# A token sum of the first pair moved from VectorE to POOL

**Profiler page.** The page is one execution under the profiler, slowest core; times in us unless marked ns, Lnnn a source line. Parts: engine busy times, 40 slices in busy tenths (PEclk is TensorE's granted clock), DMA queues, the critical chain, the costliest instruction groups (busy, mean ns, idle before and its releaser), DMA issues.

```text
span 688.2 us, 10357 instructions
## 1 busy us (share of the span) xinstructions
PE 680.9 (99%) x3616; PEld 563.5 (82%) x3616; DVE 492.8 (72%) x751; ACT 277.3 (40%) x477; POOL 333.9 (49%) x310
## 2 busy tenths in 40 slices
PE   8999999999999999999999999999999999999997
PEld 7778888888888888788888888888888888888886
DVE  6795365667688568778654376878797688969884
ACT  4578744344343434345455422224042313341340
POOL 4678679596878969782000013324140404134543
PEclk9999999999999999999999999999999999999999
DMA  6169997997848767461688975749585965724683
GB/s 236 55 216 345 325 308 260 312 394 262 304 142 287 241 247 269 174 224 35 213 299 290 305 233 161 250 135 365 160 311 170 379 215 171 261 76 150 248 311 148
DMA packets 99027, 163.25 MB, mean 237 GB/s; under 512 B 9888, under 2 KB 47008, under 8 KB 96160
## 3 DMA queue, kind: packets, MB, share of 16 engines
q1 hardware_dynamic: 98976, 162.58, 68.3%
HBM read 94.12 MB, written 68.43 MB: 236 GB/s over the span
## 4 chain that ended last, share of the span: by engine, by line
PE 92%; DVE 5%; issue 1%; ACT 1%; DMA 1%; SPq 0%; POOL 0%; DVEq 0%; ACTq 0%; POOLq 0%
PE bank L1637 29%; PE bank L1639 29%; PE bank L1638 29%; PE bank L1847 2%; PE bank L1764 1%; PE bank L1856 1%; PE bank L1776 1%; DVE hb L1410 1%; DMA raw<-in_w_v 1%; DVE hb L1351 1%; PE bank L1690 1%; DVE xt_lo L1276 1%; DVE xt_lo L1531 0%; DVE rb L1199 0%; PE bank L1654 0%
## 5 line engine op out<-in xcount | busy, mean ns | idle before, releaser
L1637 PE MATMUL bank<-xt_hi,wop_hi 128*128 128x512 f32 x352 | 137.8, 392 | 0.4 <-DVE xt_lo L1276 0.2
L1639 PE MATMUL bank<-xt_hi,wop_lo 128*128 128x512 f32 x352 | 137.1, 389 | 0.0
L1638 PE MATMUL bank<-xt_lo,wop_hi 128*128 128x512 f32 x352 | 137.0, 389 | 0.0
L1637 PE MATMUL bank<-xb_hi,wop_hi 128*128 128x512 f32 x272 | 107.1, 394 | 0.0
L1639 PE MATMUL bank<-xb_hi,wop_lo 128*128 128x512 f32 x272 | 106.0, 390 | 0.0
L1638 PE MATMUL bank<-xb_lo,wop_hi 128*128 128x512 f32 x272 | 105.9, 389 | 0.0
L741 POOL TENSOR_TENSOR hb<-hb 128x512 f32<-128x512 f32 x7 | 11.3, 1614 | 178.0 <-DVE hb L1433 178.0
L1063 ACT ACTIVATE h_hi<-hb 128x512 fp32r<-128x512 f32 x57 | 34.3, 631 | 126.2 <-DVE hb L1410 125.2
L1637 PEld LDWEIGHTS bank<-xt_hi,wop_hi 128*128 128x128 f32 x352 | 66.1, 188 | 15.1 <-DVE u L1334 1.1
L1637 PE MATMUL bank<-h_hi,wd 128*128 128x512 f32 x200 | 78.2, 391 | 0.1
L1639 PE MATMUL bank<-h_hi,wd 128*128 128x512 f32 x200 | 77.9, 389 | 0.0
(11 more groups left out here) (158 smaller groups left out, 1269.2 us busy)
## 6 DMA issues: line engine op xcount, KB each, us to landing
ops_dram<-wop_hi SPq DMA_DIRECT2D x60, 256.0 KB, 4.6
ops_dram<-wop_lo SPq DMA_DIRECT2D x60, 256.0 KB, 4.6
wop_hi<-ops_dram SPq DMA_DIRECT2D x60, 256.0 KB, 3.6
wop_lo<-ops_dram SPq DMA_DIRECT2D x60, 256.0 KB, 4.6
raw<-in_w_in SPq DMA_DIRECT2D x20, 512.0 KB, 4.2
wd<-seven_dram SPq DMA_DIRECT2D x7, 896.0 KB, 6.0
raw_down<-in_w_down SPq DMA_DIRECT2D x8, 512.0 KB, 5.4
q_dram<-rb SPq DMA_DIRECT2D x4, 1024.0 KB, 6.9
```

The source lines that it names most:

```text
L1637: pe.matmul(out, w[0], a[0], start=first, stop=False, skip_group_check=onto)
L1638: pe.matmul(out, w[0], a[1], start=False, stop=False, skip_group_check=onto)
L1639: return pe.matmul(out, w[1], a[0], start=False, stop=last, skip_group_check=onto)
```

**Timings so far.**

| | before |
|---|---|
| median of 3 runs | 690.42 us |
| profiled execution, its own time | 689.98 us |
| its span in the trace | 688.2 us |
| TensorE matmul (PE) busy | 680.9 us, 99% |
| VectorE (DVE) busy | 492.8 us, 72% |
| ScalarE (ACT) busy | 277.3 us, 40% |
| POOL (GpSimd) busy | 333.9 us, 49% |
| mean granted TensorE clock | 0.999 |

**Task.**

```python
x = L0_attn_x                              # (1, 2048, 512), float32
xn = _layernorm(x, axis=-1)
# attention
q = k = xn @ Wqk + bqk
v = silu(xn @ Wv + bv)
u = silu(xn @ Wu + bu)
q, k, v = elu(heads(q)), elu(heads(k)), heads(v)       # 16 heads of 32
kv = einsum('bhnd,bhne->bhde', k, v)
s = (u * layernorm(q @ kv, ln_g, ln_b)) @ Wo + bo
# gated feed-forward, 2048 hidden
g = silu((silu(xn @ w_gate.T) * (xn @ w_up.T)) @ w_down.T)
out = x + s * g
```

**Change tried.** In the first pair, T4's sum is issued by POOL, between the weight sums of group K0+1 and the last low part of group K0's weights. VectorE no longer makes it; after T3's low part it makes T1's. ScalarE's high part of T4 waits for POOL's count. The other lines adapt the counts of the two semaphores, also for the second pair, whose operations stay where they are.

```diff
@@ POOL @@
             def token_sum_fourth():
 
                 b21 = two(ra, 1)
-                pool.wait_ge(t_sum_dve, 6)
+                pool.wait_ge(t_sum_dve, 5)
                 pool.tensor_tensor(two(rb, T4), b21, two(rb, T2), ALU.subtract).then_inc(t_sum_pool, 1)
@@
             weight_sums(group(0, K0 + 1))
+            pool.wait_ge(x_copied, copied(0, NB - 1))
+            pool.wait_ge(t_sum_dve, 2)
+            pool.tensor_tensor(two(rb, T4), two(ra, 1), two(rb, T2), ALU.subtract).then_inc(t_sum_pool, 1)
             weight_los(group(0, K0), range(3, 4))
             weight_los(group(0, K0 + 1))
@@ ScalarE, t_his @@
                     if op == T2:
-                        act.wait_ge(t_sum_dve, (2, 6)[p])
+                        act.wait_ge(t_sum_dve, (2, 5)[p])
                     if op == T3 and p == 0:
                         act.wait_ge(t_sum_dve, 3)
                     if op == T3 and p == 1:
+                        act.wait_ge(t_sum_pool, 2)
+                    if op == T4 and p == 0:
                         act.wait_ge(t_sum_pool, 1)
-                    if op == T4 and p == 0:
-                        act.wait_ge(t_sum_dve, 4)
                     if op == T4 and p == 1:
-                        act.wait_ge(t_sum_pool, 2)
+                        act.wait_ge(t_sum_pool, 3)
@@ VectorE @@
-                    dve.wait_ge(t_sum_dve, 5)
+                    dve.wait_ge(t_sum_dve, 4)
                     dve.tensor_tensor(two(rb, T2), b22, two(rb, T1), ALU.subtract).then_inc(t_sum_dve, 1)
@@
             token_sums_at_start()
             t_los(0, range(0, 2))
-            dve.wait_ge(t_sum_dve, 2)
-            dve.tensor_tensor(two(rb, T4), two(ra, 1), two(rb, T2), ALU.subtract).then_inc(t_sum_dve, 1)
             t_los(0, range(2, 3))
@@
                 x_op_los(3)
-                dve.wait_ge(t_sum_pool, 2)
+                dve.wait_ge(t_sum_pool, 3)
```

**Outcome.** The kernel needs nearly the same time, 0.28% more.

The changed kernel takes 692.9 us (median of 6 runs, 692.07 to 693.56), beside 690.4 us for the kernel before (6 runs, 689.7 to 691.21): a ratio of 1.0028, 95% interval 1.0015 to 1.0042, so 1.0 to 2.9 us slower. The medians themselves lie 2.5 us apart, a quotient of 1.0036, which is inside that interval. The forecast was 690.3 us, with 689.7 to 691.0 us as its range.

What follows compares the result with a forecast made beforehand. The prediction took TensorE to bound the kernel; weighing its 0.37 us stall against overlap delays, a change between -0.3 and +0.2 us, it summed 690.42 - 0.1 = 690.3 us, 8 times in 10 within 689.7 to 691.0.

Steps and rivals of the forecast that it cites:

- what the relief is worth: Before the fourth product: taking T4's sum out of VectorE ahead of T1's low part removes TensorE's stall of 0.37 us.
- That POOL's sum fits in: Before 39.09 us: POOL, idle 7.78 us, makes T4's sum from 32.9 to about 35.3, before ScalarE's copy at 36.6.
- The price of an overlap: Beside POOL's sum: each of two or three VectorE operations may grow by 0.42 us, from 1.22 to 1.64.
- The forecast's row of POOL: Profile row at 39.09 us, after POOL's idle 7.78 us, cited by the prediction; two operations together, 2.98 us.
- Where the stall would come: First group: T3's low part at 37.3 to 37.7, T1's at 38.4 to 38.9; TensorE stands 0.1 to 0.6 us.
- The strongest way to the other side: First group: mutual hold for POOL's 2.40 us, T2's, T3's, T1's low parts late, 1.5 us more, 691.9 us; slower 5%.

**Why the prediction was wrong.**

T1 to T4 are the four sums of tokens that TensorE multiplies, each 128x1024; the low part of a sum is the rest that its rounding leaves. The first group is the first seven products that use them; T2's sum is wanted for the second, T3's for the third, T1's for the fourth, T4's for the sixth.

**The main cause.** The kernel is 1.0 to 2.9 us slower (ratio 1.0028, 1.0015 to 1.0042), and 1.5 us of that is lost in the first group, because VectorE and POOL don't work side by side on these operations: with both operands in SBUF, an operation of the one waits until the running instruction of the other has ended. POOL's subtraction (T4's sum), 2.40 us long, thus stands in VectorE's sequence as if it were issued there, ahead of T2's low part. That low part took 3.41 us instead of 1.22, and TensorE, busy 99% of the time, lost 1.79 us before the product that reads it. With POOL's instruction moved to tiles that nobody else uses, the kernel took 693.09 us, with the same 3.42 us low part; with the instruction left out it took 690.53 us.

**What bounds the kernel, and what the relief is worth: right.** The prediction said that TensorE's 0.37 us before the fourth product was all there was to gain. It is gone in the changed kernel, and with the sum left out on both engines the first group took 9.52 us instead of 10.04, so that stall and its after-effects were 0.52 us.

**That POOL's sum fits in because POOL is idle and the result isn't wanted early: true, and beside the point.** POOL's idle 7.78 us were real, and the sixth product never waited for T4. The sum was to be done 1.3 us before ScalarE copies T4; held, it ended at 36.89 us, 0.13 before that copy. POOL's weight parts, which were to come no later, came earlier (38.45 us instead of 39.09) and met VectorE's low parts there. But an idle engine is free only if what it needs besides is free. VectorE ran operations on two SBUF operands without a pause from 33.4 to 40.7 us, so POOL's 2.40 us had to come out of VectorE's time, in exchange for the 1.14 us that VectorE had given up.

**The price of an overlap: the step that failed.** The prediction took a VectorE operation that had grown from 1.22 to 1.64 us beside POOL and read 0.42 us as a price per operation. It is the rest of the instruction that was running. The forecast's row of POOL, 2.98 us for two operations, hides this, because it lumps two sizes. One by one, in the trace before:

```profile
39.09 0.74 POOL L695 TENSOR_TENSOR wop_lo<-raw,wop_hi 128x256 fp32r<-128x256 f32 x1 [7.78 <-ACT wop_hi L866]
39.79 2.27 POOL L695 TENSOR_TENSOR wop_lo<-raw,wop_hi 128x512 fp32r<-128x512 f32 x1
42.03 1.29 POOL L695 TENSOR_TENSOR wop_lo<-wsum,wop_hi 128x512 fp32r<-128x512 f32 x1
```

POOL's first one came ahead of VectorE's operation of 39.27 and kept its 0.74 us, to 39.83; VectorE's had 0.56 us to wait by the records, and grew by 0.42. POOL's second one, which takes 1.29 us when nothing holds it, took 2.27, because VectorE's was running until 40.91. Against an instruction of 2.40 us the same reading gives more than 2 us: T2's low part was held for 2.2. The right sum was there to be made, as an estimate from the trace before: POOL's 2.40 us from the end of T3's sum near 34.0, T2's low part at 36.4 to 37.5, and TensorE, which wanted it at 35.81, about 1.8 us late, less the 0.37 us that go: some 1.4 us more. Measured in the group: 1.52 us.

**Where the stall would come: wrong.** The prediction looked at T3's and T1's low parts, with 0.7 us and no slack. It was T2's, the first one issued after POOL's instruction had the turn. TensorE wanted it at 35.81 us in the trace before, where it was done at 35.26. When POOL's sum was made to ask after T2's low part, T1's took the 3.41 us and the stall stood before the fourth product, 1.43 us long.

**The strongest way to the other side: this is what happened.** The prediction named a mutual hold for the whole 2.40 us, priced it at 1.5 us more and 691.9 us, and left it with 5% for slower. The mutual hold is there, though POOL's sum held only one low part; T3's and T1's came late behind it. That its price of 1.5 us is the measured 1.52 us of the group is partly luck, since it was not worked out from the place of the stall; the run's median is 1.0 us above its time, and the interval of the ratio (691.4 to 693.3 us from 690.4) holds it.

**Order and length, apart.** With the sum left on VectorE, but ahead of the low parts where POOL's instruction now falls, the first group took 0.33 us more than before. The change took 1.52. So about a fifth of the loss is where the work stands, and four fifths that POOL needs 2.40 us for what VectorE does in 1.14.

This is what the Trainium skill states in "SBUF — State Buffer", sections "SBUF: two separate sides" and "Who interferes with whom": a VectorE operation with two SBUF inputs and a GpSimd operation that reads SBUF compete for one pair of ports, which is held exclusively for a whole instruction, and the order of issue decides who is blocked. The trace agrees, with the 0.96 us that POOL's sum stood behind T3's sum and the 2.2 us that T2's low part stood behind POOL's. That the cause is a port, no run here shows; they show that it isn't the tile.

**What stays open.** From the first group on, the trace after is 0.1 us longer than the one before, and those of the other kernels differ from the one before by -0.3 to +1.2 us outside the group. The largest piece of that is a single wait of 0.74 us for a load near 553 us, with POOL's sum asking later. In the changed kernel a delay of 0.3 us arises near 64 us and is made good by 79 us. The medians differ by 2.5 us and the group explains 1.5, which the interval, from 1.0 us, allows. Part of the rest may be scatter between sets of runs, which is not shown: the kernel before had a median of 690.4 us in its 6 runs and of 691.05 in 22 others. Against those 22, the kernels without the sum, with POOL's subtraction on other tiles, with VectorE's sum put earlier and with POOL's sum put later differ by -0.5, +2.0, +0.1 and +1.5 us, and their first groups by -0.52, +1.52, +0.33 and +1.07.

**What to carry to other kernels.**

Before an operation goes to POOL because POOL is idle, see what VectorE does in that stretch. If, as here, it works on two SBUF operands all the time and POOL's operation reads SBUF, count the two engines as one queue: POOL's full duration goes in ahead of VectorE's next such operation, and moving pays only if that operation can wait so long. When an overlapped operation has grown, compare the growth with what was left of the other engine's instruction before you call it a price per operation.

**What the runs showed of the hardware.**

- The hold is for a whole instruction and in turns. The engine that starts first keeps its normal duration (VectorE 1.23 and 1.22 us, begun 0.11 and 0.17 us ahead of POOL), the other is held (POOL 3.36 and 3.30 us for 2.40), and VectorE's next one is held in its turn (3.41 us both times). In the kernel before, the turns are POOL's 0.74 us in full, VectorE's 1.64 instead of 1.22, and POOL's 2.27 instead of 1.29.
- A held instruction is recorded as busy: VectorE's busy time rose by 1.9 us with one operation fewer, and no idle time shows.
- In the trace before, VectorE's operation that reads one operand from PSUM didn't hold POOL: POOL's 128x256 sum at 30.57 us took its usual 0.74 us within VectorE's operation that began at 30.39 and took 1.21 us. This is the only kind of overlap without a price that these rows show:

```profile
30.57 0.74 POOL L686 TENSOR_TENSOR wsum<-raw,wsum 128x256 f32<-128x256 f32 x1
...
30.39 1.21 DVE L1266 TENSOR_TENSOR rb<-bank,ra 128x1024 f32<-128x1024 f32 x1
```
